# A prologue with weights laid out at launch and two norm groups, and score halves in two row ranges in the lead

## The diff under test

Weights come in already transposed and in five inputs; the turns through TensorE, and the copies after them, go. The norm runs in a group of 8 token tiles and one of 24. All 12 gate and up pieces of chunks 0 and 1 run in the prologue, and 20 pieces in place of 16 precede the first lead step. The v copies on VectorE move ahead of the splits of q. In the lead, the second half of each first-pass step takes `qb`, `kb` (rows 0 to 47), so `load_b` of the first two units is issued right after `load_a`, and the v stack has a load and a semaphore of its own.

```diff
             sp.wait_ge(q_stored[0][0], 64)
             load_a(0, 0)
+            load_b(0, 0)
             store_q(1, 0)
             sp.wait_ge(q_stored[1][0], 64)
             load_a(0, 1)
+            load_b(0, 1)
             for c in range(2):
                 store_q(c, 1)
             sp.wait_ge(v_ones, 3)
             sp.wait_ge(v_all_ready, 8)
-            load_b(0, 0)
+            for par in range(2):
+                load_v(0, par)
...
+            act.dma_start(wT[:, 0:W_O0, :], wf_in[:, 0:W_O0, :]).then_inc(wf_loaded[0], 16)
+            act.dma_start(w_int[:, 0:9, :], wi_in[:, 0:9, :]).then_inc(wi_loaded[0], 16)
+            act.dma_start(cols[:, 0:8], vec_in).then_inc(vec_loaded, 16)
+            act.dma_start(bo_b[:, :, :], bo_in.partition_broadcast(P)).then_inc(bo_loaded, 16)
+            act.dma_start(wT[:, W_O0:7, :], wf_in[:, W_O0:7, :]).then_inc(wf_loaded[1], 16)
+            act.dma_start(w_int[:, 9:18, :], wi_in[:, 9:18, :]).then_inc(wi_loaded[1], 16)
...
+            for c in range(EARLY):
+                take_xnT0(c)
+            for n in range(EARLY * BLK):
+                if n == BLK:
+                    std0(1)
+                silu_and_up(0, n, n, silu0, up0)
+            for c in range(EARLY, NC):
+                take_xnT0(c)
...
+            statistics0(0)
+            normalise0(0)
+            cast_weights(0)
+            statistics0(1)
+            normalise0(1)
...
             for a in range(START_A):
                 max_step(a, a)
+                if a == 4:
+                    cast_weights(1)
+                    subtract_pairs()
...
-            pe.wait_ge(w_loaded, 16 * 8)
-            pe.wait_ge(wz_ready, 1)
-            for g in range((NW + 3) // 4):
...
-                    last = turn(ps[:, g % 2, (n % 4) * D:(n % 4 + 1) * D], w_nat[:, n, :])
-                last.then_inc(w_turned, 1)
...
+            for c in range(EARLY):
+                turn_xn0(c)
+            pe.wait_ge(w_cast, 1)
+            for c in range(EARLY):
+                pe.wait_ge(xnT_ready, c + 1)
+                for r in range(2 * BLK):
+                    swiglu0((2 * BLK + TPC) * c + r)
+            for c in range(EARLY, NC):
+                turn_xn0(c)
...
-                mm = nc.tensor.matmul(ps[:, 2 * (pos % 2) + half, :], qa[rows, par, h, tt * P:(tt + 1) * P],
-                                      ka[rows, par, half * CH:(half + 1) * CH], start=True, stop=True)
+                if a < START_A and half == 1:
+                    if s == 0:
+                        pe.wait_ge(b_in[par], B_LOADS)
+                    rows, q, k = slice(0, PROWS), qb, kb
+                else:
+                    q, k = qa, ka
+                mm = nc.tensor.matmul(ps[:, 2 * (pos % 2) + half, :], q[rows, par, h, tt * P:(tt + 1) * P],
+                                      k[rows, par, half * CH:(half + 1) * CH], start=True, stop=True)
...
-A_LOADS, B_LOADS = 16 * 4, 16 * 5
+A_LOADS, B_LOADS = 16 * 4, 16 * 4
...
-PIECES_FIRST = 16
+PIECES_FIRST = 20
+LN_GROUPS = ((0, 2 * TPC), (2 * TPC, NT))
```

More of the change, by code:

```diff
@@ L60, with build @@
 ARENA = 44 * CH
-W_Q0, W_O0, W_Q1, W_K1, W_V1, W_O1, W_KV0 = range(7)
+W_Q0, W_KV0, W_O0, W_Q1, W_K1, W_V1, W_O1 = range(7)
 W_GATE, W_UP, W_DOWN = (7, 16), (10, 19), (13, 22)
 NW = 25
-def build(nc, x_in, Wq0, bq0, Wk0, Wv0, bv0, Wo0, bo0, wg0, wu0, wd0,
-          Wq1, bq1, Wk1, bk1, Wv1, bv1, Wo1, bo1, beta1, wg1, wu1, wd1, out):
+def build(nc, x_in, wf_in, wi_in, vec_in, bo_in, out):
     ctx = ExitStack()
@@ L147, in build @@
         int_words = part(18 * D)
-        w_nat = nat_words.rearrange("p (n d) -> p n d", d=D)
         w_int = int_words.bitcast(I32).rearrange("p (n d) -> p n d", d=D)
@@ L183, in build @@
         x_loaded = [sem(f"x_loaded{n}") for n in range(NC)]
-        w_loaded = sem("w_loaded")
-        wi_loaded = sem("wi_loaded")
-        small_loaded = sem("small_loaded")
+        wf_loaded = [sem(f"wf_loaded{n}") for n in range(2)]
+        wi_loaded = [sem(f"wi_loaded{n}") for n in range(2)]
+        vec_loaded = sem("vec_loaded")
+        bo_loaded = sem("bo_loaded")
         kb_ones = sem("kb_ones")
-        wz_ready = sem("wz_ready")
         w_cast = sem("w_cast")
-        w_turned = sem("w_turned")
-        w_ready = sem("w_ready")
         wdiff_ready = sem("wdiff_ready")
@@ L195, in build @@
         x_biased = sem("x_biased")
-        stats_step = sem("stats_step")
+        stats_step = [sem(f"stats_step{n}") for n in range(2)]
         std_ready = sem("std_ready")
@@ L217, in build @@
         b_in = [sem(f"b_in{n}") for n in range(2)]
+        v_in = [sem(f"v_in{n}") for n in range(2)]
         m_in = [sem(f"m_in{n}") for n in range(2)]
@@ L391, in load_b @@
                 moves = stacks(qb, kb, 0, i, par)
-                moves.append((v_st[:, par, :, :, :].rearrange("p k s c -> p (k s c)"),
-                              v_all[:, ds(i, 1), :, :, :].rearrange("p i k s c -> p (i k s c)")))
                 wait(sp, pv_done, GROUPS * (u - 1))
@@ L396, in load_b, with load_v @@
                     sp.dma_start(dst, src).then_inc(b_in[par], 16)
+            def load_v(i, par):
+                wait(sp, pv_done, GROUPS * (2 * i + par - 1))
+                sp.dma_start(v_st[:, par, :, :, :].rearrange("p k s c -> p (k s c)"),
+                             v_all[:, i, :, :, :].rearrange("p k s c -> p (k s c)")).then_inc(v_in[par], 16)
             def load_m(i, par):
@@ L496, in during @@
                     store_ctx(i - 1, 1)
-                load_b(i, 1)
+                if not is_first(i):
+                    load_b(i, 1)
+                    load_v(i, 1)
                 if not is_first(i):
@@ L512, in during @@
                     load_b(i + 1, 0)
+                    load_v(i + 1, 0)
                 if not last2:
@@ L559, in _ @@
             nc.gpsimd.memset(pair[:, :], 0.0).then_inc(consts_ready, 1)
[L561 to L576, removed]
             nc.gpsimd.memset(v_all[:, :, :, :, :], 0.0).then_inc(v_ones, 1)
@@ L580, in _ @@
                 nc.gpsimd.memset(v_all[:, :, :, s, 16 + s:17 + s], 1.0).then_inc(v_ones, 1)
-            pool.wait_ge(small_loaded, 16 * 15)
             pool.wait_ge(consts_ready, 2)
@@ L588, in bias_x @@
             def bias_x(c):
+                pool.wait_ge(bo_loaded, 16)
                 pool.wait_ge(xn_ready, TPC * (c + 1))
@@ L667, in _, with std0 @@
         def _(act):
[L669 to L682, removed]
-            for g in range((NW + 3) // 4):
[L685 to L688, removed]
+            act.dma_start(wT[:, 0:W_O0, :], wf_in[:, 0:W_O0, :]).then_inc(wf_loaded[0], 16)
[4 more added lines that the diff above has]
+            act.dma_start(w_int[:, 9:18, :], wi_in[:, 9:18, :]).then_inc(wi_loaded[1], 16)
+            def std0(n):
+                lo, hi = LN_GROUPS[n]
+                act.wait_ge(stats_step[n], 2 * (hi - lo) + 1)
+                nc.scalar.activation(rstd[:, lo:hi], vare[:, lo:hi], ACT.Sqrt).then_inc(std_ready, 1)
+            std0(0)
             def silu_and_up(layer, n, at, act_g, up):
@@ L699, in silu_and_up, with take_xnT0 @@
                         nc.scalar.copy(up[:, slot, :], src).then_inc(gu_taken[layer], 1)
-            for c in range(NC):
+            def take_xnT0(c):
                 act.wait_ge(x_turned, c + 1)
                 nc.scalar.copy(xnT[:, c * CH:(c + 1) * CH], ps[:, 2 + c % 2, :]).then_inc(xnT_ready, 1)
-                if c % 2 and c // 2 in range(1, 1 + EARLY):
-                    silu_and_up(0, c // 2 - 1, c // 2 - 1, silu0, up0)
-            act.wait_ge(small_loaded, 16 * 15)
+            for c in range(EARLY):
[6 more added lines that the diff above has]
+                take_xnT0(c)
+            act.wait_ge(vec_loaded, 16)
             for h in range(2):
@@ L726, in _ @@
                 split = c if c > 1 else None
-                for k in range(EARLY if c == 0 else 0, BLK):
+                for k in range(BLK if c >= EARLY else 0):
                     silu_and_up(0, BLK * c + k, (BLK * c + k) % (2 * BLK), silu0, up0)
@@ L812, in _ @@
         def _(dve):
-            nc.vector.memset(w_nat[:, W_KV0, :], 0.0)
-            nc.vector.memset(cols[:, :], 0.0).then_inc(wz_ready, 1)
             def invert_std(r, v, t, s, n):
@@ L827, in invert_std @@
                 dve.wait_ge(s, n + 4)
[L830 to L846, removed]
@@ L847, in _, with statistics0 @@
-            dve.wait_ge(small_loaded, 16 * 15)
-            nc.vector.tensor_scalar(bq0c, bq0c, Q_SCALE, None, ALU.mult).then_inc(bq_scaled, 1)
[L851 to L858, removed]
+            def statistics0(n):
+                lo, hi = LN_GROUPS[n]
+                m = hi - lo
+                for t in range(lo, hi):
+                    if t % TPC == 0:
+                        dve.wait_ge(x_loaded[t // TPC], 16)
+                    nc.vector.bn_stats(stats[:, t, :], xres[:, t, :]).then_inc(stats_step[n], 1)
+                dve.wait_ge(stats_step[n], m)
+                for t in range(lo, hi):
```

(82 more changed lines are left out.)

## What the kernel has to compute

```python
xn = layernorm(x)
# layer 0: 16 query heads of 8, one shared key and value head of 8
q = (xn @ Wq.T + bq) * 8**-0.5;  k = xn @ Wk.T;  v = xn @ Wv.T + bv
attn = softmax(q k^T) v @ Wo.T + bo            # over 1024 keys
ffn  = (silu(xn @ Wg.T/127) * (xn @ Wu.T/127)) @ Wd.T/127   # hidden 384
x = x + attn + ffn
# layer 1: 64 heads of 2, softmax over the 2 features, causal linear attention, and such an ffn
x = x + linear_attention(layernorm(x)) + ffn(layernorm(x))
```

## Baseline

| what | value |
|---|---|
| time, median of 3 runs | 926.78 us (913.06 to 931.07) |
| the profiled execution: its own time | 910.82 us |
| the profiled execution: span of the trace | 909.0 us |
| PE busy | 834.2 us (92%) |
| DVE busy | 724.6 us (80%) |
| ACT busy | 709.8 us (78%) |
| PE's share of the chain that ended last | 85% |
| L1154, first-pass matmuls | 1024 of 384 ns |
| L888, maxima on DVE | 512 of 1210 ns |
| mean granted clock of PE | 0.968 |

### Its profile

How to read it: one execution, slowest core, us unless ns; L and a number is a source line. 1 busy time by engine, 2 the same in 40 slices (tenths; PEclk the granted TensorE clock), 3 DMA queues, 4 the chain that set the end, 5 groups by cost and what they waited for, 6 DMA issues and landing times.

```text
span 909.0 us, 17502 instructions
## 1 busy us (share of the span) xinstructions
PE 834.2 (92%) x7041; PEld 281.4 (31%) x7041; DVE 724.6 (80%) x838; ACT 709.8 (78%) x1283; POOL 183.8 (20%) x181
## 2 busy tenths in 40 slices
PE   1999999999999999999999999999999897788786
PEld 1444443222222222222222222222222223444444
DVE  5645676999999999999999999999994006575565
ACT  1744336999999999999999999999998897565650
POOL 6166660000010010010001001001001005465642
PEclk9999996999999999999999999999999699898998
DMA  6063113123121231223212312123021102010001
GB/s 169 10 125 70 47 42 61 23 46 67 29 70 36 66 75 35 48 69 58 49 36 58 77 30 70 35 64 88 2 48 56 42 1 73 0 36 23 13 12 35
DMA packets 38361, 45.33 MB, mean 50 GB/s; under 512 B 12948, under 2 KB 27812, under 8 KB 36744
## 3 DMA queue, kind: packets, MB, share of 16 engines
q1 hardware_dynamic: 35016, 42.50, 20.7%
q10 hardware_dynamic: 2784, 1.58, 0.7%
q0 software_dynamic: 480, 0.14, 0.1%
HBM read 26.10 MB, written 13.63 MB: 44 GB/s over the span
## 4 chain that ended last, share of the span: by engine, by line
PE 85%; ACT 8%; DVE 3%; issue 1%; DMA 1%; SPq 1%; POOL 0%; DVEq 0%; ACTq 0%
PE ps L1189 32%; PE ps L1175 29%; PE ps L1064 8%; PE ps L1154 5%; PE ps L1081 3%; PE ps L1270 3%; ACT probs L773 2%; ACT qa L748 1%; ACT L697 1%; DMA xres<-_attn_hidden_states_dram 1%; PE ps L1246 1%; PE ps L1272 1%; ACT arena L697 1%; PE ps L1253 1%; PE ps L1242 1%
## 5 line engine op out<-in xcount | busy, mean ns | idle before, releaser
L888 DVE TENSOR_REDUCE negmax<-ps 128x1 f32<-128x1024 f32 x512 | 585.6, 1210 | 48.9 <-PE ps L1154 48.9
L773 ACT ACTIVATE probs<-ps 128x512 f32<-128x512 f32 x1024 | 549.1, 595 | 34.6 <-PE ps L1175 12.9
L1189 PE MATMUL ps<-probs,v_st 128*32 128x256 f32 x4096 | 330.7, 395 | 10.3 <-ACT probs L773 10.3
L1175 PE MATMUL ps<-qb,kb 50*128 50x512 bf16 x1024 | 315.1, 386 | 4.4 <-ACT probs L773 3.6
L1154 PE MATMUL ps<-ka,qa 48*128 48x512 bf16 x1024 | 312.1, 384 | 1.3 <-DVE negmax L888 1.3
L1189 PEld LDWEIGHTS ps<-probs,v_st 128*32 128x32 f32 x4096 | 81.0, 108 | 227.8 <-ACT probs L773 214.6
L1175 PEld LDWEIGHTS ps<-qb,kb 50*128 50x128 bf16 x1024 | 63.7, 93 | 221.7 <-ACT probs L773 209.4
L1064 PE MATMUL ps<-xnT,wT 128*128 128x512 f32 x192 | 96.3, 622 | 13.3 <-ACT arena L697 11.1
L603 POOL TENSOR_TENSOR arena<-arena 128x512 f32<-128x512 f32 x48 | 61.2, 1275 | 152.5 <-ACT arena L699 151.7
L321 POOL CAST nm_parts<-nm_turned 128x32 bf16<-128x32 f32 x15 | 3.1, 209 | 435.0 <-DVE nm_turned L896 435.0
L1154 PEld LDWEIGHTS ps<-ka,qa 48*128 48x128 bf16 x1024 | 58.6, 94 | 25.6 <-DVE negmax L888 18.1
(11 more groups left out here) (115 smaller groups left out, 482.3 us busy)
## 6 DMA issues: line engine op xcount, KB each, us to landing
qa<-q_near SPq DMA_DIRECT2D x16, 256.0 KB, 4.2
qb<-q_near SPq DMA_DIRECT2D x16, 256.0 KB, 4.3
v_st<-arena SPq DMA_DIRECT2D x16, 256.0 KB, 4.1
c_scr<-ctx_raw SPq DMA_DIRECT2D x16, 256.0 KB, 2.0
xres<-_attn_hidden_states_dram SPq DMA_DIRECT2D x8, 256.0 KB, 6.4
q_near<-arena SPq DMA_DIRECT2D x32, 64.0 KB
q_far<-arena SPq DMA_DIRECT2D x32, 64.0 KB
qa<-q_far SPq DMA_DIRECT2D x16, 128.0 KB, 4.2
```

Of the source, the lines that this page charges most:

```text
L773: nc.scalar.activation(probs[:, g % 2, k, :], ps[:, b_bank(g, k), :], ACT.Exp).then_inc(exp_done, 1)
L888: nc.vector.tensor_reduce(negmax[:, par, h, tt:tt + 1], ps[:, slot:slot + 2, :], AX.XY, ALU.max, negate=True).then_inc(max_taken, 1)
L1175: nc.tensor.matmul(ps[:, b_bank(g, k), :], kb[rows, par, kt * P:(kt + 1) * P], qb[rows, par, 4 * slot + k, :], start=True, stop=True).then ...
L1189: last = nc.tensor.matmul(ps[32 * q:32 * q + 32, 7, cols], v_st[:, par, kt, slot, :], probs[:, g % 2, q, cols], start=(u_g == 0 and half = ...
```

## On the chip

Slower: a run takes 2.2% more time than it did.

Over 4 runs each, the changed kernel took 930.99 us (930.39 to 936.92) and the one before 919.92 us (912.58 to 931.07). By the comparison it is 1.0222 times as long, 95% interval 1.0185 to 1.0259. The change made the kernel slower.

The account below looks back on a forecast made before the run. The prediction took PE to bound the stretch from 53.4 to about 132 us. Paired halves, 9.7 us, plus four earlier pieces, 3.2 us, gave 12.9 us off 926.8 us: 914 us, range 902 to 926.

Parts of the forecast that it names:

- 44 lead steps with paired halves: Lead: a step's two halves in different rows take 0.32 us, not 0.54; 0.22 us saved in each, 9.7 us.
- four pieces done earlier: Before the first lead step: four more feed-forward pieces run there, so about 3.2 us leave the PE-bound stretch.
- main loop and second layer are as they were: Main loop and second layer: claimed unchanged, with no term in the sum.
- The first step starts about where it did: Prologue: some 3 us won by earlier projections, about as much given back, so the first lead step stays near 53.4 us.
- a cost that the prediction had named: Prologue: v copies of 1.67 us now stand ahead of the q splits, part of about 3 us given back.
- DVE still keeps up: Lead: with 1.5 us per step left, DVE at 1.21 us per maximum still keeps up; GpSimd grows tighter.
- The way to the other side: Lead: longer idle brings half clock, squeezed GpSimd feed-forward work stalls ScalarE, then PE; gain lost, 930 us; no separate chance.

## Looking back

### Why the prediction was wrong

The prediction was 914 us, 902 to 926, from 9.7 us for 44 lead steps with paired halves and 3.2 us for four pieces done earlier. Measured were 930.99 and 935.92 us in two sets, ratios 1.0222 and 1.0264. The 12.9 us were taken from 926.8 us, a median of three runs of which two had the longer outcome of the kernel before, while the rows came from a run of 910.82 us. From that run the same sum gives about 898 us, an estimate. So the forecast missed by more than its own number shows: prologue and lead lost some 7 us in place of winning 12.9, and a later stretch cost 17 to 18 us more.

**The main cause, and the step that failed most: "main loop and second layer are as they were".** Their instructions were, their time was not. Of the 20.6 us between the two profiled spans, 18.2 us lie in the last unit of the main loop, where TensorE, after a stall of 2.4 us, ran at half clock (0.50) from 712 us to the loop's end at 770 us; before, full clock was back from 725 us. With 80 companion matmuls that keep TensorE denser there, the changed kernel took 915.73 us; with four matmuls more at the transposes of the last unit, 922.33 us; with four useless matmuls between lead and main loop, 918.64 us. The kernel before has a longer outcome too, in 19 of 51 runs, some 16 us above the others, at a lower mean clock (0.947 to 0.952 against 0.964 to 0.974); that it is the same stretch was not seen in a trace, but with companions none of 7 runs had it. The changed kernel had it in 10 of 10. What in its course brings this about every time stays open: it is not a later last unit alone, for with the new prologue and without the pairs that unit came at 719.87 us and the clock came back. The range left this stretch out, though the runs before, 913.06, 926.78 and 931.07 us, already lay in two groups.

**"The first step starts about where it did" failed too.** The prediction held some 3 us won by earlier projections against 3 us lost. Nothing was won. The earlier gate and up work put GpSimd's operations beside VectorE's normalising operations, and four of these took 1.29 to 1.36 us in place of 0.34 us: the last token tiles were normalised by 33.2 us, not 29.2 us. TensorE waited for them, the kv projection began 0.9 us later, ran at half clock and took 3.6 us, not 1.9, and k was split 2.6 us later. The v copies of 1.67 us, now ahead of the q splits, made it 4.2 us for the load of the stacks, a cost that the prediction had named. The first step started 4.0 us late, and its second half 6.5 us. This is read from the traces; no run kept GpSimd out of the way.

**A cost that the prediction did not have: the next lead steps.** The second stacks and the stores behind them in one queue made ScalarE wait 4.5 us for a q store (0.7 us without these stacks), and VectorE's cast and differences took 4.8 us, 73.9 to 78.7 us, in which no maximum was taken. From step 1 to step 9 the lead lost 8.3 us more, and in a second trace 10.4 us. "DVE still keeps up" held on average, and not there, nor in the last steps, where a chain of three maxima, 3.50 us, is what the lead waits for.

**The paired halves and the pieces: the sizes were right, the sum was not.** A pair took 0.32 us, as predicted. From the ninth step on, 30 steps took 53.0 us in place of 61.1 us; with the old prologue and the pairs alone they took 54.7 us, 0.21 us less for each, where 0.22 us was forecast. But that kernel won only 3.3 us in all (ratio 0.9964), since its first full step came 4.2 us later and its ninth 5.6 us later; with the new prologue and no pairs the kernel lost 0.99%. That leaves 0.63% lost, close to what the changed kernel loses when the long stretch is kept out: 0.81% (0.61% to 1.01%) with four useless matmuls ahead of the main loop, and 915.73 against 907.9 us with companions in both.

**The way to the other side had the right time by luck.** It put 930 us on half clock after the idle before the lead and on GpSimd's feed-forward work. That stretch was there, 0.50 at 57 to 66 us, but with TensorE kept busy through it the time hardly fell, 914.95 against 915.73 us. The half clock that cost was 650 us later. GpSimd did cost time, but in the prologue, through VectorE; in the early lead ScalarE waited for a store.

### What to carry to other kernels

Where a kernel's runs lie in two groups, find the stretch of the trace whose granted clock differs before a change is judged by its time: here two groups lie 16 us apart, and a change of some 1% could land in either. And take a forecast from a run of the same group as the rows it is worked out from. A change of an early stage can bring a later stage, whose code is the same, to a course in which the clock does not come back, so compare a change also with the later stage held dense in both kernels. Before work is taken off a path, follow what gates its first step: 44 cheaper steps won 3.3 us, since the loads that made them cheap put the first full one 4.2 us later.

### What the runs showed of the hardware

In one stretch a busy TensorE did not get its full clock back. In the last unit of the changed kernel it was busy in 38.00 of 38 us with score matmuls of 50 rows and products into 32 columns, at 0.50. The same groups ran on at 0.98 to 1.00 once the clock was back. It returned with companions in other rows (1.00 from 730 us) and during four added fp32 matmuls of 128 rows by 512 columns (0.66 at 730 to 740 us, then 1.00). At the 8 transposes of 128 rows, which all these kernels have, it returned in the kernel before and not in the changed one. The Trainium skill, TensorE: Matmul & The Clock Gate, Part 1: The HAM clock gate, says that "the default state is throttled, and activity releases the throttle", and that the ramp penalty is under 1% of a typical span. The traces agree that denser work releases it, but here being busy was not enough, and a stretch late in the kernel cost 18.2 of 929.6 us, 2.0%.

VectorE's short operations grew sixfold beside GpSimd. Three on 128x64 elements in the lead took 1.29, 1.17 and 1.20 us while GpSimd was at work, and three of the same lines and shapes 0.21, 0.20 and 0.19 us right after, when GpSimd was idle, as the timeline of the changed kernel shows:

```profile
74.71 1.29 DVE L849 TENSOR_TENSOR w_diff<-wT 128x64 f32<-128x64 f32 x1
76.03 1.17 DVE L851 COPY wT<-w_diff 128x64 f32<-128x64 f32 x1
77.12 1.20 DVE L852 TENSOR_SCALAR wT<-w_diff 128x64 f32<-128x64 f32 x1
78.23 0.21 DVE L849 TENSOR_TENSOR w_diff<-wT 128x64 f32<-128x64 f32 x1
78.48 0.20 DVE L851 COPY wT<-w_diff 128x64 f32<-128x64 f32 x1
78.59 0.19 DVE L852 TENSOR_SCALAR wT<-w_diff 128x64 f32<-128x64 f32 x1
```

GpSimd's operations there ended at 75.92, 77.15 and 78.26 us, and the three long ones at 76.00, 77.20 and 78.32 us, so they look like operations that waited for GpSimd to end. The four normalising operations in the prologue, 1.29 to 1.36 us in place of 0.34 us, show the same. The Trainium skill, SBUF — State Buffer, SBUF: two separate sides, says that the two engines share a pair of ports as an exclusive lock, held for the whole instruction; the trace agrees with that, and no run here took GpSimd away to show it.
